# Zero products in the embedding chain, and the second sequence's affine step one unit later

## The diff under test

Six runs of zero products stand in the chain where four stood. The first has 8 products in place of 7; the two between the small layers become 512 columns wide in place of 256; one of 512 columns is added before the first transposes and one of 256 after the last; the closing run has 8 in place of 6. The four constants of the second sequence each grow by one: ScalarE takes the time-norm logarithm and exponential after unit 2, and VectorE takes the affine constants with h_hi, h_all and h_lo after units 3, 4 and 5. TIME_AT (the time factors) and LOGITS_AT stay.

```diff
--- before.py
+++ after.py
@@ -40,10 +40,10 @@
 ROUTE_AT = 6
 STATS_AT = 0
 TIME_AT = 1
-TIME_RSTD_AT = 1
-AFFINE_AT = 2
-H_AT = 3
-SPLIT_AT = 4
+TIME_RSTD_AT = 2
+AFFINE_AT = 3
+H_AT = 4
+SPLIT_AT = 5
 PREFILL = 4
 EXP_AT = 7
 COMBINE_T_AT = 12
@@ -826,28 +826,30 @@
                         m.then_inc(xn_t_ready, 1)
 
             pe.wait_ge(zeros_ready, 1)
-            keep_warm(7, T)
+            keep_warm(8, T)
             pe.wait_ge(params_loaded, 16)
             for n in range(2):
                 pe.wait_ge(onehot_ready, n + 1)
                 m = mm(small_ps[0:SE, 0:B], param("subj_emb"), onehot[:, n, :], n == 0, n == 1)
             m.then_inc(subject_mm, 1)
-            keep_warm(1, HALF)
+            keep_warm(1, T)
             pe.wait_ge(subject_act, 1)
             mm(small_ps[:, 2:2 + B], param("hyp_w1"), emb_t[:, :]).then_inc(subject_mm, 1)
-            keep_warm(2, HALF)
+            keep_warm(2, T)
             pe.wait_ge(params2_loaded, 16)
             pe.wait_ge(subject_act, 2)
             mm(small_ps[:, 4:4 + B], param("hyp_w2"), hyp_1[:, :]).then_inc(subject_mm, 1)
+            keep_warm(1, T)
             pe.wait_ge(consts_ready, 3)
             transpose_tokens(0, range(2))
             pe.wait_ge(subject_act, 3)
             mm(small_ps[0:SH // 2, 6:6 + B], param("sty_w1"), hyp_2[:, :]).then_inc(subject_mm, 1)
             transpose_tokens(0, range(2, TT))
+            keep_warm(1, HALF)
             pe.wait_ge(subject_act, 4)
             mm(small_ps[:, 8:8 + B], param("sty_w2")[:, 0:P], sty_1[:, :]).then_inc(subject_mm, 1)
             mm(beta_ps[:, 0:B], param("sty_w2")[:, P:2 * P], sty_1[:, :]).then_inc(subject_mm, 1)
-            keep_warm(6, T)
+            keep_warm(8, T)
 
             def high_passes(u):
```

## The computation

```python
h = (x - mu) * rsqrt(var + 1e-05) * ln_g + ln_b
h_norm = (h - h.mean(1)) * rsqrt(h.var(1) + 1e-08)
hyp = relu(subj_emb[subject_ids] @ hyp_w1 + hyp_b1) @ hyp_w2 + hyp_b2
sty = relu(hyp @ sty_w1 + sty_b1) @ sty_w2 + sty_b2
gamma, beta = split(sty, 2)
h = h_norm * (softplus(gamma) + 1e-08)[:, None] + beta[:, None]
probs = softmax(h @ router_w)            # top 2 of 8, gates scaled to sum 1
hid = relu(einsum('nd,edf->nef', h, exp_w1) + exp_b1)
eout = einsum('nef,efd->ned', hid, exp_w2) + exp_b2
y = x + einsum('ned,ne->nd', eout, combine)
# then pairs of features are rotated by theta and phi
```

## Where the time went without the edit

| what | value |
|---|---|
| median of three runs | 112.67 us (111.95 to 114.23) |
| profiled execution, its own time | 112.32 us |
| its span, first to last instruction | 110.5 us |
| PE busy | 104.5 us (95%) |
| VectorE busy | 80.3 us (73%) |
| ScalarE busy | 81.7 us (74%) |
| GpSimd busy | 62.0 us (56%) |
| PE busy from 17 to 25 us | 6.61 of 8.00 us |
| PE busy from 25 to 60 us | 35.00 of 35.00 us |

### One profiled run, no edit

The page is one execution under the profiler, slowest core; times in us unless marked ns, Lnnn a source line. Parts: engine busy times, 40 slices in busy tenths (PEclk is TensorE's granted clock), DMA queues, the critical chain, the costliest instruction groups (busy, mean ns, idle before and its releaser), DMA issues.

```text
span 110.5 us, 1566 instructions
## 1 busy us (share of the span) xinstructions
PE 104.5 (95%) x451; PEld 81.7 (74%) x451; DVE 80.3 (73%) x180; ACT 81.7 (74%) x147; POOL 62.0 (56%) x94
## 2 busy tenths in 40 slices
PE   5899999869999999999999999999999999999990
PEld 2365488638878888888888888888888888888860
DVE  0487979799997697977777776868683789595730
ACT  3226558994999997979797979797979997978440
POOL 4767729992009449997898981313133889440400
DMA  3998994000000399980000000000000000000005
GB/s 97 332 359 225 424 408 169 0 0 6 0 3 12 134 259 353 421 349 12 0 0 0 0 0 3 0 0 0 6 0 0 0 0 0 0 0 3 0 0 190
DMA packets 3880, 10.40 MB, mean 94 GB/s; under 512 B 544, under 2 KB 1056, under 8 KB 3872
## 3 DMA queue, kind: packets, MB, share of 16 engines
q1 hardware_dynamic: 3680, 10.25, 25.2%
q0 software_dynamic: 64, 0.00, 0.7%
q10 hardware_dynamic: 128, 0.05, 0.2%
HBM read 9.75 MB, written 0.56 MB: 93 GB/s over the span
## 4 chain that ended last, share of the span: by engine, by line
PE 82%; DVE 6%; ACT 3%; DMA 3%; issue 2%; ACTq 0%; DVEq 0%
PE z_ps L812 42%; PE o_all L812 39%; DMA packed<-params_dram 3%; DVE hid_lo L753 1%; ACT hid_hi L525 1%; PE o_all L815 1%; DVE t_stats L610 1%; ACT z_ps L527 1%; DVE h_all L670 1%; ACT h_hi L471 1%; DVE stats L578 0%; DVE t_mv L612 0%; DVE t_s L643 0%; DVE t_s L646 0%; ACTq L445 0%
## 5 line engine op out<-in xcount | busy, mean ns | idle before, releaser
L753 DVE TENSOR_TENSOR hid_lo<-z_ps,hid_hi 128x512 fp32r<-128x512 f32 x64 | 43.6, 688 | 18.8 <-ACT z_ps L527 17.9
L525 ACT ACTIVATE hid_hi<-z_ps,packed 128x512 fp32r<-128x512 f32 x53 | 36.6, 691 | 12.8 <-PE z_ps L812 9.6
L527 ACT ACTIVATE z_ps<-z_ps,packed 128x512 f32<-128x512 f32 x64 | 42.0, 658 | 1.2
L406 POOL TENSOR_TENSOR y_sum<-y_sum,weighted 128x512 f32<-128x512 f32 x15 | 19.4, 1295 | 23.8 <-DVE weighted L766 23.4
L812 PE MATMUL o_all<-hid_lo,w_hi 128*128 128x512 f32 x64 | 25.1, 393 | 1.2 <-DVE hid_lo L753 1.2
L812 PE MATMUL z_ps<-h_hi,w_hi 128*128 128x512 f32 x64 | 25.6, 400 | 0.1
L812 PE MATMUL o_all<-hid_hi,w_hi 128*128 128x512 f32 x64 | 25.2, 394 | 0.0
L812 PE MATMUL z_ps<-h_hi,w_lo 128*128 128x512 f32 x64 | 25.2, 393 | 0.0
L812 PE MATMUL o_all<-hid_hi,w_lo 128*128 128x512 f32 x64 | 24.9, 389 | 0.0
L812 PE MATMUL z_ps<-h_lo,w_hi 128*128 128x512 f32 x64 | 24.5, 390 | 0.0
L342 POOL TENSOR_TENSOR w_lo<-w_raw,w_hi 128x512 fp32r<-128x512 f32 x16 | 20.5, 1285 | 2.1 <-ACT w_hi L476 1.0
(11 more groups left out here) (130 smaller groups left out, 67.7 us busy)
## 6 DMA issues: line engine op xcount, KB each, us to landing
w_raw<-exp_w_dram SPq DMA_DIRECT2D x8, 512.0 KB, 9.9
combine_all<-combine_dram SPq DMA_DIRECT2D x6, 512.0 KB, 8.2
combine_all<-combine_dram SPq DMA_DIRECT2D x4, 256.0 KB, 3.8
x_tok<-x_tokens_dram SPq DMA_DIRECT2D x2, 256.0 KB, 3.2
y_sum<-x_features_dram SPq DMA_DIRECT2D x1, 512.0 KB, 8.8
out_dram<-out_sb SPq DMA_DIRECT2D x1, 256.0 KB, 2.1
out_dram<-out_sb SPq DMA_DIRECT2D x2, 128.0 KB, 2.1
packed<-params_dram SPq DMA_DIRECT2D x1, 251.5 KB, 3.2
```

What stands on the lines that cost most here:

```text
L406: nc.gpsimd.tensor_tensor(y_sum[:, b, :], y_sum[:, b, :], weighted[g % NT][:, :], ALU.add)\
L525: nc.scalar.activation(hid_hi[u % NH][:, :], z_ps[u % NZ][:, :], ACT.Relu, bias=bias)\
L527: nc.scalar.activation(z_ps[u % NZ][:, :], z_ps[u % NZ][:, :], ACT.Relu, bias=bias)\
L753: nc.vector.tensor_tensor(hid_lo[u % NH][:, :], hid, hid_hi[u % NH][:, :].bitcast(F32), ALU.subtract).then_inc(lo_ready, 1)
```

## A guess before measuring

The end was taken as set by the start of the second sequence's logits, which hangs on VectorE writing h_all. The sum +0.2 - 0.65 + 0.35, about -0.1 us, gave no real change: 112.5 us, range 111.3 to 114.0.

## Measured

The kernel now needs 0.98% more time.

| | before | after |
|---|---|---|
| median of 20 runs | 112.28 us | 113.72 us |
| lowest to highest | 111.76 to 115.53 us | 112.02 to 118.23 us |
| profiled execution, its own time | 112.32 us | 114.95 us |
| its span | 110.5 us | 113.2 us |
| PE busy | 104.5 us | 106.5 us |

The ratio after to before is 1.0098, with a 95% interval of 1.0069 to 1.0128: about 1% slower, clear of noise. The ratio is taken over the undisturbed runs of each kernel and leaves out those far above its fastest, so it can differ from the ratio of the medians. The granted clock is the share of TensorE's full rate that the profile records; 1.00 is 2.4 GHz and 0.50 is 1.2 GHz. The profiled execution is one of the longer ones of the changed kernel; 12 of its 20 runs have spans of 111.6 to 112.0 us.

What follows compares the result with a forecast made beforehand.

Steps and rivals of the forecast that it cites:

- 0.2 us lost in the embedding chain: Opening: the added zero products, some delaying transposes, lose 0.2 us if the rate rises halfway down the chain.
- 0.65 us won: Opening: the first four real products at 0.23 us each would make the stage 0.65 us shorter.
- 0.35 us lost by a later h_all: Before the second sequence's logits: one more VectorE subtraction of 0.6 us puts h_all 0.35 us later for a given start.
- The step that failed: From about 25 us TensorE shows no idle time, so the logits' start at 24.06 us sets the end.
- my strongest way to the slower side: Opening: rate not rising early, chain 0.95 us later, closing products ending about 0.9 us after h_hi, 114.3 us; slower 0.04.
- The opening: Zero products up to the first product on h_hi: more zero work may bring full rate early, 0.65 us won, 0.2 lost.
- The constants: Second sequence: later constants remove hid_lo waits of 0.35 and 0.82 us, which return as one before the logits; h_all 0.35 us later.

## Afterwards

### Why the prediction was wrong

I had forecast no real change, about -0.1 us, as the sum of 0.2 us lost in the embedding chain, 0.65 us won because the first real products would run at full rate, and 0.35 us lost by a later h_all. The measured kernel is 1% slower (ratio 1.0098, interval 1.0069 to 1.0128), some 1.1 us. The time of 113.72 us lay inside the range that was given, but the direction did not come out.

**The main cause: the granted clock of TensorE falls behind the second sequence's logits.** The step that failed is the one that let the start of the logits alone set the end of the kernel: every product after them was taken at 0.23 us, because PE has no idle time there, and the idle time ahead of them was priced by its length alone. In the trace of the changed kernel the products from 27.07 to 30.44 us are 0.43 us apart at a granted clock of 0.50, and the distance from the logits to the last weighted product grew from 82.48 to 84.09 us: 1.6 us, more than the whole measured loss. That this is the loss and not a companion of it is shown best by one change. With ten zero products in the wait before the logits, and nothing else changed, the clock stayed at 1.00 and the distance was 82.47 us; over ten runs the median span was 110.4 us, against 111.9 us for the changed kernel, nine of them had a mean clock of 1.000, and the ratio to the kernel before was 1.0005 (0.9955 to 1.0055). Two more things fit. In 19 of 20 runs of the changed kernel the mean clock is below 0.99, against nine of 25 of the kernel before, and its one run at 1.000 was the fastest, 112.02 us against 113.36 us for the next. And with the new zero products, the old constants and six more zero products in the three short waits the ratio was 0.9849 (0.9721 to 0.9977, four runs only), against 1.0087 (1.0046 to 1.0127) without those six.

The fall was not my strongest way to the slower side. I had named the rate that does not rise early, with closing zero products that overrun h_hi by 0.9 us. That does occur, but smaller: in the first profiled execution of the changed kernel ScalarE finished h_hi 0.80 us later than before (13.06 against 12.26 us, where I had 0.95 us), and the first product on it started 0.37 us after that (0.15 us before), so it was 1.02 us late. By the time of the first product on h_lo only 0.57 us of it were left. Even that execution, of 114.95 us, was long chiefly by the fall of 1.6 us.

The Trainium skill, in "TensorE: Matmul & The Clock Gate", section "What's actually happening", says that the matmul array's clock is held at half unless recent activity releases it, by a monitor that does not restart with the kernel. The traces agree on the two rates, 0.43 and 0.23 us per product of 512 columns, and on the same program rising at different moments: about 13.4 us in one execution of the changed kernel and about 15.9 us in another. By that rule a filled gap keeps the clock, which the filled wait bears out.

**The opening was right in kind and larger than I took it, where the rate rose early.** I had 0.65 us won less 0.2 us lost. With the zero products alone the full rate came at 4.7 us, and the small products of the chain ran faster too: the first product on h_lo came 0.95 us earlier (13.95 against 14.90 us) and the logits 0.85 us earlier. In both profiled executions of the changed kernel itself the rate rose late, and the longer chain then cost 0.57 us in the first of them. Ten runs with the zero products alone include two with a mean clock of 1.000 and spans of 111.0 and 111.3 us, which fits that cost.

**The constants went nearly as told.** The waits of 0.35 and 0.82 us for hid_lo came back as one of 2.48 us before the logits, and h_all was later: I had 0.35 us, and from the first product on h_lo to the logits it measured 0.47 us with the constants alone (9.63 against 9.16 us) and 0.48 us in the changed kernel. What I missed was that idle time has a second price besides its length.

The parts make up the ordinary run: a span of 110.5 us, less 0.95 us for the earlier opening, plus 0.48 us for the later h_all, plus 1.6 us for the fall, is 111.6 us, and most runs of the changed kernel have 111.6 to 112.0 us. That these runs rise early is worked out from that sum; none of them was profiled. One fall of 3.4 us takes a span of 111.9 us to a mean clock of 0.985; three of these runs have 0.969, so they had a further low stretch whose place is not known. For the profiled execution, with its late rise, the parts are 110.5 plus 0.57, 0.48 and 1.6 us, together 113.2 us, as measured.

**What stays open** is which executions fall. Neither the moment of the rise nor the kind of wait decides it alone. The clock fell behind short waits of 0.32, 0.84 and 0.22 us when the rate had risen at 4.7 us, and behind a wait of 2.48 us when it had risen at about 13.4 us. It did not fall in the profiled execution of the kernel before, with much the same short waits, nor with the constants alone, behind 2.45 us of waiting; in both the rate had risen at about 13.5 us. The constants' own share in how often the clock falls is open too: with them alone, six of ten runs took 113.4 us or more, all six with a mean clock of 0.937 to 0.983, but none of them was profiled. And with the wait filled, seven of ten runs took 2.1 to 3.5 us more than their span, where the changed kernel takes about 1.8 us; no run here shows why.

### What to carry to other kernels

Where TensorE is the bound, idle time in front of it can cost twice: by its length, and by the products that may run at half rate behind it, which is to be looked for as a stretch with a granted clock of 0.50 and products 0.43 us apart where PE is busy all the time. Zero products that bring the full rate early gain little if later waits are left open; fill those as well, in a bank that nothing else uses at that time. Test the fill on the whole time and over many runs: here the wait filled with ten zero products brought the span back by 1.5 us, but part of its runs lost time outside the span. Whether gathering short waits into one makes a fall likelier is not shown; the clock fell behind both kinds.

### What the runs showed of the hardware

- The granted clock fell to the 0.50 level with PE's longest wait at only 0.84 us (two shorter ones and the narrow logits around it), and in another kernel it survived 2.45 us of waiting.
- A fall lasted 3.4 us in two traces and cost 1.6 us in each; in a third it lasted 6.8 us and cost 3.05 us.
- Once, a wait of 1.57 us for a late parameter load, at 4.6 to 6.2 us, was followed by a granted clock of 0.51 from 7.8 to 14.8 us.
- The granted clock is printed as 1.00 over the opening of each profile even where the zero products are 0.43 us apart. Before the first rise, only the distance between products tells the rate.
- The mean granted clock of a run counts low stretches that cost nothing: in one trace it is 0.63 over the last 1.2 us, where no product runs, and a run with a mean of 0.967 had a span of 110.4 us, against 110.7 us for two runs of the same kernel at 1.000.
